# A state-space scan between two mixture-of-experts layers: dt*u moved from GpSimd to VectorE, two diagonals of B from VectorE to GpSimd

## The edit

VectorE computes dt*u of the next chunk, half by half, at the two steps where it had built the diagonals (at the first chunk two steps earlier, right behind dt). GpSimd no longer computes dt*u; it builds three diagonals of the next chunk, before its products of steps 3, 6 and 9. The first chunk's own diagonals stay where they were: two on VectorE, two on GpSimd. ScalarE's fourth diagonal is unchanged, and the waits count the new writers.

```diff
@@ -888,8 +888,8 @@
                 if st == 0:
                     e.wait_ge(*F[0].at("x", 8))
                 if n == 0:
-                    wait(e, "diag", 2 * q + 2)
-                    wait(e, "diag_pool", q + 2)
+                    wait(e, "diag", 2)
+                    wait(e, "diag_pool", 3 * q + 2)
                     wait(e, "diag_act", q)
                     wait(e, "dtuT", 2 * q + 2)
                 for k in range(4):
@@ -1105,8 +1105,8 @@
 
             def bt_copy(b):
                 wait(e, "bt_psum", b + 1)
-                wait(e, "diag", 2 * b)
-                wait(e, "diag_pool", b and b + 1)
+                wait(e, "diag", b and 2)
+                wait(e, "diag_pool", 3 * b - 1)
                 wait(e, "diag_act", b - 1)
                 nc.scalar.activation(BT[:, :, :], ps[:, 4, 0:4 * NS].rearrange("p (k n) -> p k n", k=4), ACT.Copy)\
                     .then_inc(M("BT"), 1)
@@ -1256,6 +1256,14 @@
                 nc.vector.scalar_tensor_tensor(out=DT[:, h, :], in0=ps[:, 6 + h, :], scalar=0.0, in1=DTU[:, h, :],
                                                op0=ALU.max, op1=ALU.add).then_inc(M("dt"), 1)
 
+            def dtu(b, h):
+                wait(e, "dt", 2 * b + h + 1)
+                wait(e, "h", b + 1)
+                nc.vector.tensor_tensor(DTU[:, h, :].rearrange("p (k b s) -> p b k s", k=4, b=2),
+                                        DT[:, h, :].rearrange("p (b k s) -> p b k s", k=4, b=2),
+                                        HH[b % 3][:, h, :].rearrange("p (b k s) -> p b k s", k=4, b=2), ALU.mult)\
+                    .then_inc(M("dtu"), 1)
+
             def y_out(q, h):
                 wait(e, "summed", 4 * q + 2 * h + 2)
                 wait(e, "sg", q + 1)
@@ -1296,6 +1304,8 @@
             stats(8, 20)
             dt(0, 0)
             dt(0, 1)
+            dtu(0, 0)
+            dtu(0, 1)
             for m in range(6):
                 tap(1, m // 3, m % 3)
             for g in range(5, 8):
@@ -1317,8 +1327,8 @@
                         dt(1, n)
                     if q >= 1 and n == 0 and back:
                         dt(b, 1)
-                    if n - (3 if q == 0 else 0) in (0, 1) and back:
-                        diagonal(b, n - (3 if q == 0 else 0))
+                    if n - (q == 0) in (0, 1) and back:
+                        dtu(b, n - (q == 0))
                     if q == NQ and n == 0:
                         last_times_c()
                         ln_stats(e, LST[1], 0, 3, lambda i: mamba_residual_ahead(e, i))
@@ -1349,14 +1359,6 @@
                                         Cf[q % 2][:, 2 * gp:2 * gp + 2].rearrange("p g b t -> p b g t"), ALU.mult)\
                     .then_inc(M("prod"), 1)
 
-            def dtu(b, h):
-                wait(e, "dt", 2 * b + h + 1)
-                wait(e, "h", b + 1)
-                nc.gpsimd.tensor_tensor(DTU[:, h, :].rearrange("p (k b s) -> p b k s", k=4, b=2),
-                                        DT[:, h, :].rearrange("p (b k s) -> p b k s", k=4, b=2),
-                                        HH[b % 3][:, h, :].rearrange("p (b k s) -> p b k s", k=4, b=2), ALU.mult)\
-                    .then_inc(M("dtu"), 1)
-
             def diagonal(b, k):
                 wait(e, "BT", b + 1)
                 wait(e, "dbu", STEPS * (b - 1))
@@ -1364,16 +1366,14 @@
                                         BT[:, k, :].unsqueeze(2).broadcast_to([P, NS, 64]), ALU.mult)\
                     .then_inc(M("diag_pool"), 1)
 
-            for q in range(-2, NQ):
+            e.wait_ge(*F[0].at("sum", 8))
+            diagonal(0, 3)
+            diagonal(0, 2)
+            for q in range(NQ):
                 for n in range(STEPS):
-                    if n < C2 and q + 1 >= 0 and q + 1 < NQ:
-                        dtu(q + 1, n)
-                    if n == 9 and q + 1 >= 0 and q + 1 < NQ:
-                        if q == -1:
-                            e.wait_ge(*F[0].at("sum", 8))
-                            diagonal(0, 3)
-                        diagonal(q + 1, 2)
-                    if 0 <= STEPS * q + n < STEPS * NQ - 1:
+                    if n in (3, 6, 9) and q + 1 < NQ:
+                        diagonal(q + 1, n // 3 - 1)
+                    if STEPS * q + n < STEPS * NQ - 1:
                         times_c(STEPS * q + n)
 
         def constants_tensor(e):
```

## The computation

```python
x = x + 0.5 * ffn(layernorm(x))          # top 3 of 64 experts
x = x + attn(layernorm(x))
x = x + 0.5 * ffn(layernorm(x))

def attn(x):                             # INTER = 256, DST = 16, DTR = 64
    raw, gate = split(x @ W_in, 2)
    h = silu(causal_conv4(raw) + conv_b)
    ts, B, C = split(h @ W_x, [64, 80])
    dt = softplus(ts @ W_dt + b_dt)
    dA = exp(dt[..., None] * -exp(A_log))
    dBu = dt[..., None] * B[:, :, None, :] * h[..., None]
    # state = dA * state + dBu;  y = sum over DST of state * C
    y = scan(dA, dBu, C) + h * D
    return (y * silu(gate)) @ W_out
```

## Baseline

| | |
|---|---|
| time, median of 3 | 793.32 us (790.13 to 796.82) |
| profiled execution: time, span | 788.83 us, 787.1 us |
| busy in the span: PE, VectorE (DVE), ScalarE (ACT), GpSimd (POOL) | 664.1, 608.0, 438.8, 489.9 us |
| scan, DVE L1271, x128 | 285.5 us, 2269 ns each |
| product with C, POOL L1348, x127 | 305.2 us, 2435 ns each; idle before them 14.1 us, 14.0 of it for the scan |
| dt*u, POOL L1355, x16 | 26.3 us, 1643 ns each |
| dBu, PE matmuls L899, x8192 | 154.8 us, 278 ns each |

### Its profile

The page is one execution under the profiler, slowest core; times in us unless marked ns, Lnnn a source line. Parts: engine busy times, 40 slices in busy tenths (PEclk is TensorE's granted clock), DMA queues, the critical chain, the costliest instruction groups (busy, mean ns, idle before and its releaser), DMA issues. The chain is left out here.

```text
span 787.1 us, 27862 instructions
## 1 busy us (share of the span) xinstructions
PE 664.1 (84%) x11782; PEld 398.3 (51%) x11782; DVE 608.0 (77%) x1042; ACT 438.8 (56%) x917; POOL 489.9 (62%) x308
## 2 busy tenths in 40 slices
PE   6538999978858888999998989989998439999957
PEld 2524555548534445454454545445545234565547
DVE  7993555535699998999999999999999974555525
ACT  2301555543587888889798887886633103444420
POOL 3004666520149998999999999999981006666420
PEclk8858999998979999999999999999998658999979
DMA  8997999617265432554524254542007906998447
GB/s 273 399 325 225 375 362 321 201 62 279 59 149 121 106 100 45 139 110 124 124 59 132 61 138 110 138 110 57 3 4 276 366 1 198 378 370 267 158 132 311
DMA packets 87111, 141.08 MB, mean 179 GB/s; under 512 B 9492, under 2 KB 34718, under 8 KB 85713
## 3 DMA queue, kind: packets, MB, share of 16 engines
q1 hardware_dynamic: 82576, 126.99, 52.2%
q0 software_dynamic: 4416, 12.39, 4.4%
HBM read 112.02 MB, written 27.57 MB: 177 GB/s over the span
## 5 line engine op out<-in xcount | busy, mean ns | idle before, releaser
L1348 POOL TENSOR_TENSOR BIG<-BIG,R 128x1024 f32<-128x1024 f32 x127 | 305.2, 2435 | 14.1 <-DVE BIG L1271 14.0
L1271 DVE TENSOR_TENSOR_SCAN BIG<-BIG,ps 128x1024 f32<-128x1024 f32 x128 | 285.5, 2269 | 13.9 <-PE ps L899 12.8
L899 PE MATMUL ps<-BIG,stack 64*32 64x128 f32 x8192 | 154.8, 278 | 35.4 <-DVE BIG L1271 28.5
L899 PEld LDWEIGHTS ps<-BIG,stack 64*32 64x32 f32 x8192 | 117.3, 107 | 109.6 <-DVE BIG L1271 79.1
L741 POOL DMA_INDIRECT R<-xn_dram,tok_idx x64 | 65.2, 1019 | 91.0 <-DVE row_idx L674 71.2
L755 POOL DMA_INDIRECT y_dram<-BIG,row_idx x64 | 64.6, 1010 | 64.0 <-DVE BIG L698 56.5
L683 DVE COPY BIG<-ps 128x512 f32<-128x512 f32 x64 | 44.3, 692 | 69.8 <-PE ps L518 69.8
L390 ACT ACTIVATE BIG<-BIG 128x512 f32<-128x512 f32 x64 | 40.4, 631 | 97.1 <-DVE BIG L690 97.1
L1144 ACT ACTIVATE BIG<-R,An 128x510 f32<-128x510 f32 x128 | 84.3, 710 | 5.3 <-DVE BIG L1271 5.2
L1144 ACT ACTIVATE BIG<-BIG,An 128x510 f32<-128x510 f32 x128 | 83.7, 709 | 0.2
L921 PE MATMUL ps<-BIG,fold 128*32 128x512 f32 x512 | 69.2, 611 | 0.2 <-POOL BIG L1348 0.2
(11 more groups left out here) (173 smaller groups left out, 969.8 us busy)
## 6 DMA issues: line engine op xcount, KB each, us to landing
BIG<-in_L_ffn_w SPq DMA_DIRECT2D x120, 512.0 KB, 5.6
BIG<-y_dram SPq DMA_DIRECT2D x18, 512.0 KB, 9.1
BIG<-dt_dram SPq DMA_DIRECT2D x32, 256.0 KB, 4.7
R<-c_dram SPq DMA_DIRECT2D x32, 256.0 KB, 7.2
R<-dt_dram SPq DMA_DIRECT2D x32, 256.0 KB, 5.1
y_dram<-zeros SPq DMA_DIRECT2D x3, 2048.0 KB, 16.2
y_dram<-zeros SPq DMA_DIRECT2D x6, 1024.0 KB, 8.3
xn_dram<-R POOLq DMA_DIRECT2D x2, 2048.0 KB, 11.1
```

The lines of the kernel that those rows point to most:

```text
L899: last = nc.tensor.matmul(ps[CW * slot:CW * slot + CW, 2 * (st % 2) + b, :] .rearrange("p (g k s) -> p k g s", g=2, k=4)[:, k], dT[q % 2][ ...
L1271: nc.vector.tensor_tensor_scan(state[st % 3], dA[:, st % 6].rearrange("p b g t -> p (b g t)"), ps[:, u:u + 2, :].rearrange("p b n -> p (b ...
L1348: nc.gpsimd.tensor_tensor(prod[st % RP], state[st % 3].rearrange("p (b g t) -> p b g t", b=2, g=2), Cf[q % 2][:, 2 * gp:2 * gp + 2].rearra ...
```

## On the chip

Run time stayed within half a per cent, up by 0.46%.

The changed kernel takes 793.0 us (median of 34 runs) beside 790.18 us for the kernel before in the same comparison: a ratio of 1.0046, with a 95% interval from 1.0029 to 1.0063. It is slower by about 3.6 us. The profiled execution shown here took 789.77 us with a span of 788.0 us; that single execution is shorter than every one of the 34, so the loss is read from stretches of the scan and not from the spans. (Behind the scan, from 600 to 785 us of the span, which the change leaves alone, TensorE's mean granted clock was 0.90 of full speed in it and 0.86 in the execution of the kernel before.)

The account below looks back on a forecast made before the run. The prediction took VectorE and GpSimd to bind the steady scan together, with GpSimd staying the floor. It summed -6.5 us of waits saved and +2 us on GpSimd to about -4.5 us: 788.8 us, range 782 to 796.

Parts of the forecast that it names:

- The term that failed: VectorE, per chunk: loses two diagonals of some 1.35 us, gains two dt*u of 0.65 us each; about 1.4 us less.
- GpSimd stays the floor; what can be won is its waiting for scans.: Steady scan: GpSimd still bounds; of its 11.3 us waiting for scans, VectorE's saving takes about 6 to 7 us.
- the transposes of dt*u ready some 2 us earlier: TensorE: transposes ready some 2 us earlier, as dt*u no longer queues behind GpSimd's work; avoids small stalls only.
- GpSimd loses 4.5 us per chunk and gains 4.8.: GpSimd, per chunk: sheds two dt*u and about 1.0 us stretching, gains two diagonals (3.8) and new stretching; net +0.3 us.
- The +2 us: GpSimd: its net +0.3 us per chunk, summed over seven chunks.
- The strongest way to slower: GpSimd saturated, waits remain, VectorE's short products stretch it 1 us each: +9 us, 802 us; slower by over 1%: 0.13.
- The forecast's 10 us over seven chunks: VectorE's saving of 1.4 us per chunk over seven chunks, to take about 6 to 7 us of GpSimd's waits for scans.

## Looking back

### Why the prediction was wrong

The forecast was 788.8 us, 4.5 us less than the 793.3 us of the first three runs of the kernel before. The measurement is a loss of 3.6 us by the ratio of 1.0046 (793.0 us beside 790.18). The time lies in the forecast range of 782 to 796 us, but that is luck: the direction is wrong, and the mechanism with it.

**The main cause.** VectorE's dt*u product reads two operands from SBUF, and in these traces such an instruction and a GpSimd instruction that reads SBUF do not run together: whichever starts later stands until the other has ended. (The scan and dt, which take one operand from PSUM, keep their 2.27 to 2.29 and 0.67 us beside a running GpSimd product.) The change put the first dt*u of each chunk right behind dt, which reads one operand from PSUM and takes its usual 0.67 us beside a running GpSimd product. During this dt GpSimd starts its product with C, which ends at 419.55 us of the span; dt*u starts at 417.61 and ends at 420.10. So it takes 2.49 us, 1.83 more than the second dt*u, which starts just ahead of GpSimd and takes 0.66. With GpSimd's product of that step issued as two halves, and VectorE's program untouched, the first dt*u took 1.39 us, the chunk 45.14 us instead of 46.24, and the time fell from 0.46% above the kernel before (ratio 1.0029 to 1.0063) to 0.25% below it (0.9947 to 1.0002). With dt*u issued ahead of dt it took 0.67 us and the time was 0.26% below (0.9948 to 1.0). Before the scan, where GpSimd is idle, the same instruction took 0.68 us right behind dt; neither its layout nor the order of its operands costs the rest.

The Trainium skill states this in "SBUF — State Buffer", section "Who interferes with whom": a VectorE instruction with two SBUF inputs contends with a GpSimd instruction that reads SBUF, and "Issue order, not op shape, decides who blocks." The traces agree in both directions: 2.49 us for 0.66 on VectorE where GpSimd was first, 2.72 us for 2.37 on GpSimd where VectorE was first.

**Where the time went.** The scan by stretches, in us, one execution of each kernel; a chunk is counted from the start of its first scan, and the last ends with the last scan.

| kernel | first two chunks | four middle chunks | last two chunks |
|---|---|---|---|
| before | 95.5 | 181.8 | 79.8 |
| changed | 93.9 | 185.0 | 82.8 |
| changed, dt*u issued ahead of dt | 90.5 | 181.8 | 82.0 |
| changed, GpSimd's product of the first step in halves | 94.0 | 180.6 | 82.5 |
| before, diagonals moved, dt*u left on GpSimd | 91.2 | 181.6 | 80.7 |
| changed, the last chunk's two diagonals cut short | 95.2 | 185.1 | 80.2 |

In the four middle chunks the two kernels with the first dt*u at its full 2.49 us take 185 us, and the four others 180.6 to 181.8; the first two lie 0.1 us apart. These 3.1 us are the part of the loss for which the collision is shown.

**The term that failed.** The forecast sized two dt*u on VectorE at 0.65 us each, so 1.4 us less per chunk in place of two diagonals. Undisturbed, 0.66 us was right. Measured, the two take 2.49 + 0.66 = 3.15 us where the two diagonals took 1.49 + 1.20 = 2.69: VectorE has 0.46 us more per chunk, not 1.4 less. The forecast had seen the exclusion in the trace of before (a GpSimd product of 3.36 us, a dt*u of 2.28 us beside VectorE's diagonals), but counted it as a cost of GpSimd alone. The same trace held the other direction: VectorE's first diagonal took 1.49 us, the second 1.20. The first began at 418.64 while GpSimd's short dt*u ran to 419.04, so it stood until then and took 0.29 us longer than the second. Taking that 1.26 us dt*u away from GpSimd put the product of 2.34 us in its place, and the lengthening on VectorE grew from 0.29 to 1.83 us.

**"GpSimd stays the floor; what can be won is its waiting for scans."** The forecast took 6 to 7 us off these waits. They grew, from 11.3 to 15.2 us between 290 and 560 us, because each blocked dt*u delays the next scan, for which GpSimd then waits 2.83 us. In the middle of the scan of both kernels VectorE ran nearly without a gap, so that what was added there lengthened the chunk: 45.57 to 46.24 us in one chunk, and 181.84 to 184.96 us over the four in the middle. The forecast also had the transposes of dt*u ready some 2 us earlier. The first half came 2.1 us later instead (5.27 us behind the start of the chunk's first scan for 3.17), the second 0.7 us earlier.

**"GpSimd loses 4.5 us per chunk and gains 4.8."** That made 0.3 us more per chunk, 2 us in all. Measured, GpSimd's busy time per chunk fell by 0.5 us, from 43.83 to 43.32: a diagonal takes 1.90 us, as forecast, but only the second dt*u lengthens a GpSimd product, by about 0.5 us; the first is itself the one that stands. The +2 us did not come about. GpSimd is indeed near its limit: with the diagonals moved and dt*u left on GpSimd its list filled the chunk, 45.27 us, and the time was that of the kernel before (ratio 0.9995, 0.9968 to 1.0022). So the move of the diagonals alone is not the loss.

**The last two chunks** are 3.0 us longer (82.77 us for 79.80). VectorE has no taps for a further chunk there, and GpSimd sets most of the pace: with about 3.2 us of its two added diagonals left out for the last chunk, the stretch took 80.23 us. GpSimd's own list did not grow: three diagonals and one lengthening, some 6.2 us beside the products, stand where one diagonal, two dt*u and a lengthened product made 6.5. What came on top is the 2.83 us in which it waits behind the blocked dt*u. Yet that the collision alone costs the 3.0 us is not shown: with GpSimd's product in halves this wait was 1.13 us and with dt*u issued first 0.66, and the stretch still took 82.50 and 81.97 us. This part stays open.

**The first two chunks** were 1.6 us shorter in the changed kernel (93.92 us for 95.53), although dt*u stands there too. Such a difference comes between executions as well: the kernel with the last chunk's diagonals cut short runs the same program in these chunks and took 95.22 us, 1.3 more than the changed kernel, at a granted clock of 0.85 in the first of them where the changed kernel had 0.90. In these two executions the scan as a whole is thus 3.1 + 3.0 - 1.6 = 4.5 us longer; over all runs the kernel is 3.6 us slower.

**The strongest way to slower** that the forecast named, short products on VectorE that lengthen GpSimd's work by 1 us each, was not it: that lengthening is about 0.4 to 0.5 us for each such product that starts first. What counted was the opposite direction.

**What the saving is worth without the collision.** Issuing dt*u first freed 1.83 us per chunk, but the chunk shortened by 0.86 us only, since VectorE then waited for TensorE, which ran without a gap in the last third of the chunk. The forecast's 10 us over seven chunks would not have arrived in full even so: the four middle chunks took 181.78 us with that order and 181.84 in the kernel before. Its whole time was 0.26% lower, with an interval that reaches 1.0, so a gain over the kernel before is not shown.

### What to carry to other kernels

Before moving an instruction with two SBUF operands to VectorE, look in the timeline at what GpSimd is doing at the moment when it will start: its price is its own work plus what is left of GpSimd's running instruction, and the profile books the sum as its duration, not as a wait. Among instructions of one form, a spread of durations (1.49 and 1.20, 2.28 and 1.26) is the sign; read who was first in each. Order or size took the block away here: dt*u started at the event that also releases GpSimd, with nothing ahead of it, or a short GpSimd instruction was put there.

### What the runs showed of the hardware

GpSimd starts about 0.16 us behind VectorE when both follow the end of the same scan (422.22 and 422.38 us; 413.70 and 413.87 with dt*u ahead of dt), and this is enough for VectorE to be first in every chunk looked at. When VectorE stands behind a GpSimd instruction and GpSimd has another one ready, VectorE went next in what the traces show: with the product in two halves, dt*u ended about 0.5 us after the first half, and the second half was lengthened from 1.27 to 1.74 us.
